# A recommender forward pass on one core: all crossed-feature entries fetched by indirect gathers, none looked up on TensorE

## The diff under test

The three entries that were looked up on chip are gathered like the others, so that GpSimd issues 32 single-value gathers behind the 48 row gathers. The on-chip crossed table with its load, split, row spread, one-hots, products and selections is gone. The crossed indices and the dense sum on VectorE move from block 0 to block 1; three of the one-hots of a block (the last two of field 6 and the one of field 7) are built behind the ReLU remainders of the block before, as they were for block 1 alone; the gather indices are clipped ahead of the looked-up ones; the low part of W2 is taken in two halves; the look-up of a block's second field moves behind the last layer 1 product of the block before. At the end, the sums are made without the second crossed part, which is added over all tiles as the last instruction.

```diff
-XROWS, XCOLS = VOCABS[CROSSES[0][0]], VOCABS[CROSSES[0][1]]
-XPAD = XCOLS + XCOLS % 2
-XCHUNKS = -(-XROWS // P)
-XTILES = 3
-XGROUPS = [range(t, min(t + BT, XTILES)) for t in range(0, XTILES, BT)]
...
-CROSSED = {(1, 3): [0], (2, 3): [1], (3, 1): [2]}
-CROSSED_TOGETHER = BT
...
@@ sync
-            sp.wait_ge(table_low, len(GROUPS))
-            sp.dma_start(cross_table, wc_rows).then_inc(cross_table_loaded, 16)
...
@@ gpsimd
-            nc.gpsimd.iota(col_id[:], pattern=[[1, XPAD]], base=0, channel_multiplier=0,
-                           allow_small_or_imprecise_dtypes=True).then_inc(col_id_ready, 1)
...
             pool.wait_ge(cross_index_ready, 1)
             for c in range(NX):
-                for t in range(XTILES if c == 0 else 0, TILES):
+                for t in range(TILES):
                     nc.gpsimd.indirect_dma_start(
                         out=cross[:, c, t:t + 1], out_offset=None, in_=wc[c],
                         in_offset=bass.IndirectOffsetOnAxis(ap=idx_cross[:, c, t:t + 1], axis=0),
@@ scalar
             for b in range(BLOCKS):
                 for m in range(M1):
                     relu1(b, m)
-                if b == 0:
-                    act.wait_ge(cross_table_loaded, 16)
-                    nc.scalar.copy(cross_hl[:, 0], cross_table).then_inc(cross_high, 1)
+                if 0 < b < BLOCKS - 1:
+                    looked(b + 1, 1)
                 relu2(b, 0)
                 if b + 1 < BLOCKS:
                     dense_high(b + 1)
                     looked(b + 1, 2)
                     looked(b + 1, 3)
-                if b == 0:
-                    for q in range(len(XGROUPS)):
-                        copy_row(q)
                 relu2(b, 1)
                 if b + 1 < BLOCKS:
                     looked(b + 1, 4)
@@ -484,7 +431,6 @@
                     turned_hi(b + 1, 1)
                     if b + 2 < BLOCKS:
                         looked(b + 2, 0)
-                        looked(b + 2, 1)
 
@@ vector
-                dve.wait_ge(cross_index_ready, 1)
-
-                step(nc.vector.tensor_scalar(cross_part[:], idx_cross[:, 0, :], -float(XCOLS // 2), 1.0 / XCOLS,
-                                             ALU.add, ALU.mult))
-                nc.vector.tensor_scalar(cross_row[:], cross_part[:], ROUND, -ROUND, ALU.add, ALU.add)\
-                    .then_inc(cross_row_ready, 1)
-                dve.wait_ge(cross_row_ready, 1)
-                step(nc.vector.scalar_tensor_tensor(out=cross_col[:], in0=cross_row[:], scalar=-float(XCOLS),
-                                                    in1=idx_cross[:, 0, :], op0=ALU.mult, op1=ALU.add))
-
-            def build_row_onehot(q):
-
-                dve.wait_ge(io_act, act_count(IO_AT["spread_row", q, 0]))
-                if q > 0:
-                    dve.wait_ge(io_full, IO_AT["crossed", XGROUPS[q][0] - 1, 0] + 1)
-                n = len(XGROUPS[q]) * P
-                for c in range(XCHUNKS):
-                    nc.vector.tensor_scalar(row_onehot[:, c, 0:n], row_bc[:, q * BLOCK:q * BLOCK + n],
-                                            row_id[:, c:c + 1], None, ALU.is_equal).then_inc(row_onehot_ready, 1)
-
-            def take_crossed(t):
-
-                use = ("crossed", t, 0)
-                dve.wait_ge(io_full, IO_AT[use] + 1)
-                if t == 0:
-                    dve.wait_ge(col_id_ready, 1)
-                else:
-
-                    dve.wait_ge(io_dve, dve_count(IO_AT["crossed", t - 1, 0]))
-                nc.vector.scalar_tensor_tensor(out=taken[:], in0=col_id[:], scalar=cross_col[:, t:t + 1],
-                                               in1=io_bank(use)[:, 0:XPAD], op0=ALU.is_equal, op1=ALU.mult,
-                                               accum_out=cross[:, 0, t:t + 1]).then_inc(io_dve, 1)
-
-            def take_tiles(b, place):
-                for t in crossed(b, place):
-                    take_crossed(t)
-                    if t % BT == BT - 1 and t + 1 < XTILES:
-                        build_row_onehot((t + 1) // BT)
 
...
             index_sum(idx_raw[:], 0, NF)
+
+            index_clip(idx_gather[:], 0, NG, gather_index_ready)
             index_clip(idx_look[:].rearrange("p b f s -> p (b f s)").rearrange("p (f t) -> p f t", t=TILES), NG, NF, look_index_ready)
-            index_clip(idx_gather[:], 0, NG, gather_index_ready)
             dve.wait_ge(row_id_ready, 1)
...
-            weight_low(w2_lo[:], w2_sb[:], w2_hi[:], w2_high, 1, w2_low)
+            for k in range(2):
+
+                if k:
+                    dve.wait_ge(w2_low, 1)
+                half = slice(k * M1 // 2, (k + 1) * M1 // 2)
+                weight_low(w2_lo[:, half], w2_sb[:, half], w2_hi[:, half], w2_high, 1, w2_low)
             build_onehot(1, 1)
             turned_lo(0, 0)
             build_onehot(1, 2, range(0, 2))
             for b in range(BLOCKS):
                 for m in range(M1):
                     relu_lo(b, m)
-                take_tiles(b, 3)
-                if b == 0:
-                    build_onehot(1, 2, range(2, CHUNKS[2]))
-                    build_onehot(1, 3)
+                if b + 1 < BLOCKS:
+                    build_onehot(b + 1, 2, range(2, CHUNKS[2]))
+                    build_onehot(b + 1, 3)
+                if b == 1:
                     cross_indices()
-                    dve.wait_ge(cross_high, 1)
-                    nc.vector.tensor_tensor(cross_hl[:, 1], cross_table, cross_hl[:, 0].bitcast(f32),
-                                            ALU.subtract).then_inc(cross_low, 1)
                     dense_sum()
                 if b + 1 < BLOCKS:
                     build_onehot(b + 1, 4)
-                if b == 0:
-                    build_row_onehot(0)
                 if b + 1 < BLOCKS:
                     dense_low(b + 1)
                     weigh_first(b)
-                    take_tiles(b + 1, 0)
                     turned_lo(b + 1, 0)
                     weigh_second(b)
-                    take_tiles(b + 1, 1)
                 if b + 2 < BLOCKS:
                     build_onehot(b + 2, 0)
                 if b + 1 < BLOCKS:
@@ -743,24 +649,23 @@
                     turned_lo(b + 1, 1)
                 if b + 2 < BLOCKS:
                     build_onehot(b + 2, 1)
-                if b + 1 < BLOCKS:
-                    take_tiles(b + 1, 2)
                 if b + 2 == BLOCKS:
                     add_rows()
                 if b + 2 < BLOCKS:
-                    build_onehot(b + 2, 2)
-                    build_onehot(b + 2, 3)
+                    build_onehot(b + 2, 2, range(0, 2))
 
             add_wide()
             weigh_first(BLOCKS - 1)
             weigh_second(BLOCKS - 1)
+            nc.vector.tensor_tensor(without_cross[:, 0:TILES - BT], wide_bias[:, 0:TILES - BT], deep[:], ALU.add)\
+                .then_inc(sum_ready, 1)
+            dve.wait_ge(last_done, 1)
+            nc.vector.tensor_tensor(without_cross[:, TILES - BT:], wide_bias[:, TILES - BT:],
+                                    io_bank(("last", BLOCKS - 1, 0))[:, 0:BT], ALU.add).then_inc(sum_ready, 1)
+
+            dve.wait_ge(sum_ready, 2)
             dve.wait_ge(cross_gathered[1], 16 * TILES)
-            step(nc.vector.tensor_tensor(wide_cross[:], wide_bias[:], cross[:, 1, :], ALU.add))
-            nc.vector.tensor_tensor(result[:, 0:TILES - BT], wide_cross[:, 0:TILES - BT], deep[:], ALU.add)\
-                .then_inc(result_ready, 1)
-            dve.wait_ge(last_done, 1)
-            nc.vector.tensor_tensor(result[:, TILES - BT:], wide_cross[:, TILES - BT:],
-                                    io_bank(("last", BLOCKS - 1, 0))[:, 0:BT], ALU.add).then_inc(result_ready, 1)
+            nc.vector.tensor_tensor(result[:], without_cross[:], cross[:, 1, :], ALU.add).then_inc(result_ready, 1)
 
@@ tensor
-            def spread_row(q):
-
-                use = ("spread_row", q, 0)
-                if q == 0:
-                    pe.wait_ge(cross_row_ready, 1)
-                io_free(use)
-                for k, t in enumerate(XGROUPS[q]):
-                    last = nc.tensor.matmul(io_bank(use)[:, k * P:(k + 1) * P],
-                                            cross_row[:, t:t + 1].to_broadcast([P, P]), ident16[:],
-                                            start=True, stop=True)
-                last.then_inc(io_full, 1)
-
-            def look_up_crossed(t):
-
-                use = ("crossed", t, 0)
-                io_free(use)
-                if t == 0:
-                    pe.wait_ge(cross_low, 1)
-                if t % BT == 0:
-                    pe.wait_ge(row_onehot_ready, XCHUNKS * (t // BT + 1))
-                for c in range(XCHUNKS):
-                    for part in range(2):
-                        ends = c + part == XCHUNKS
-                        last = nc.tensor.matmul(io_bank(use)[:, 0:XPAD],
-                                                      row_onehot[:, c, t % BT * P:(t % BT + 1) * P],
```

(60 more changed lines are left out.)

## What the kernel has to compute

```python
S, E, w = [s0..s7], [E0..E7], [w0..w7]     # vocabularies 125000, 25000, 12500, 375, 375, 1000, 500, 100; D = 64
wide = dense @ Wd_wide                      # dense is 2048 x 13
for si, wi in zip(S, w):
    wide = wide + wi[si]
wide = wide + wc0[S[3] * 375 + S[4]]        # first crossed part, 140625 x 1
wide = wide + wc1[S[5] * 500 + S[6]]        # second crossed part, 500000 x 1
deep_in = concatenate([dense @ Wd_deep] + [Ei[si] for Ei, si in zip(E, S)], axis=1)   # 2048 x 576
h = relu(deep_in @ W1)                      # 576 x 512
h = relu(h @ W2)                            # 512 x 256
return bias + h @ W3 + wide                 # all float32
```

## Baseline

| | |
|---|---|
| time, median of 3 runs | 114.96 us (114.87 to 115.24) |
| the profiled execution's own time | 114.74 us |
| its span in the profile | 113.0 us |
| PE (TensorE) busy | 109.6 us, 97% |
| PEld (weight loads) | 83.8 us, 74% |
| DVE (VectorE) | 79.8 us, 71% |
| ACT (ScalarE) | 57.1 us, 51% |
| POOL (GpSimd) | 79.0 us, 70% |
| chain that ended last | PE 97% |

### One profiled run, no edit

The page is one execution under the profiler, slowest core; times in us unless marked ns, Lnnn a source line. Parts: engine busy times, 40 slices in busy tenths (PEclk is TensorE's granted clock), DMA queues, the critical chain, the costliest instruction groups (busy, mean ns, idle before and its releaser), DMA issues.

```text
span 113.0 us, 1658 instructions
## 1 busy us (share of the span) xinstructions
PE 109.6 (97%) x565; PEld 83.8 (74%) x565; DVE 79.8 (71%) x184; ACT 57.1 (51%) x105; POOL 79.0 (70%) x88
## 2 busy tenths in 40 slices
PE   5999999999999999999999999999999999999992
PEld 2746775877887785888888885888888887788892
DVE  3699989968999994997998015998999006516350
ACT  5699999078593262249183262239274260408130
POOL 7577787777677777777777777777777777766000
PEclk9999999999999999999999999999999999999999
DMA  2798794459943334333344432000000000000000
GB/s 54 234 237 258 208 278 47 81 40 355 317 57 28 27 32 80 27 25 27 27 27 29 81 32 16 0 1 0 0 1 1 6 0 1 0 3 0 0 0 3
DMA packets 5240, 7.46 MB, mean 66 GB/s; under 512 B 2300, under 2 KB 2812, under 8 KB 5232
## 3 DMA queue, kind: packets, MB, share of 16 engines
q0 software_dynamic: 2464, 1.62, 17.5%
q1 hardware_dynamic: 2768, 5.74, 15.1%
HBM read 7.32 MB, written 0.03 MB: 65 GB/s over the span
## 4 chain that ended last, share of the span: by engine, by line
PE 97%; DVE 0%; issue 0%
PE l_ps L848 19%; PE l_ps L850 18%; PE l_ps L849 18%; PE io_ps L793 17%; PE io_ps L805 4%; PE l_ps L918 3%; PE io_ps L842 3%; PE io_ps L816 2%; PE io_ps L974 2%; PE l_ps L881 2%; PE io_ps L943 2%; PE l_ps L777 1%; PE l_ps L859 1%; PE l_ps L989 1%; PE l_ps L870 1%; PE l_ps L885 1%
## 5 line engine op out<-in xcount | busy, mean ns | idle before, releaser
L535 DVE TENSOR_SCALAR onehot<-idx_bc,row_id 128x512 fp32r<-128x512 f16 x76 | 39.3, 531 | 4.6 <-issue 2.7
L356 POOL DMA_INDIRECT x_pair<-in_rows_dram,idx_gather x32 | 33.7, 1052 | 9.8 <-issue 9.8
L364 POOL DMA_INDIRECT cross<-in_wc_dram,idx_cross x29 | 27.4, 944 | 8.8 <-issue 8.8
L848 PE MATMUL l_ps<-xt_hi,w_hi 128*128 128x512 f32 x56 | 22.5, 402 | 0.0
L849 PE MATMUL l_ps<-xt_lo,w_hi 128*128 128x512 f32 x56 | 22.1, 395 | 0.0
L850 PE MATMUL l_ps<-xt_hi,w_lo 128*128 128x512 f32 x56 | 22.1, 395 | 0.0
L793 PE MATMUL io_ps<-onehot,table_hl 128*128 128x512 f32 x76 | 20.8, 404 | 0.0
L356 POOL DMA_INDIRECT x_two<-in_rows_dram,idx_gather x16 | 15.8, 990 | 5.7 <-issue 4.6
L392 ACT CAST xt_hi<-io_ps 64x512 fp32r<-64x512 f32 x20 | 11.6, 578 | 14.4 <-PE io_ps L793 14.1
L793 PEld LDWEIGHTS io_ps<-onehot,table_hl 128*128 128x128 f32 x76 | 14.0, 188 | 5.3 <-DVE onehot L535 1.6
L422 ACT ACTIVATE h<-l_ps 128x512 f32<-128x512 f32 (+2 forms) x10 | 5.0, 511 | 20.2 <-PE l_ps L850 20.2
(11 more groups left out here) (106 smaller groups left out, 125.8 us busy)
## 6 DMA issues: line engine op xcount, KB each, us to landing
idx_bc<-idx_dram SPq DMA_DIRECT2D x3, 640.0 KB, 6.3
w_sb<-in_w_dram SPq DMA_DIRECT2D x4, 256.0 KB, 6.0
dense_x<-in_dense_x_dram SPq DMA_DIRECT2D x4, 154.0 KB
table<-in_wc_rows_dram SPq DMA_DIRECT2D x1, 564.0 KB, 4.5
x_pair<-in_rows_dram,idx_gather POOLq DMA_INDIRECT x32, 3.4
w_sb<-in_w_dram SPq DMA_DIRECT2D x1, 512.0 KB, 5.6
cross<-in_wc_dram,idx_cross POOLq DMA_INDIRECT x29, 2.3
x_two<-in_rows_dram,idx_gather POOLq DMA_INDIRECT x16, 3.3
```

The source lines that it names most:

```text
L356: nc.gpsimd.indirect_dma_start(out=x_two[:, t // 2, t % 2 * ROW:(t % 2 + 1) * ROW] if f == 2 else x_pair[:, t, f * ROW:(f + 1) * ROW], out ...
L364: nc.gpsimd.indirect_dma_start(out=cross[:, c, t:t + 1], out_offset=None, in_=wc[c], in_offset=bass.IndirectOffsetOnAxis(ap=idx_cross[:, c ...
L535: nc.vector.tensor_scalar(onehot[:, CHUNK0[i] + c, :], idx_bc[:, b % (BLOCKS - 1), i, :], row_id[:, c:c + 1], None, ALU.is_equal).then_inc ...
L848: nc.tensor.matmul(dst, w_hi, a_hi, start=start, stop=False)
```

## Timing with the edit

New time over old: 0.9805, so faster.

| | before | after |
|---|---|---|
| time, median of 10 runs each | 115.03 us (114.66 to 115.50) | 112.87 us (112.44 to 113.32) |
| ratio | | 0.9805, 95% interval 0.9783 to 0.9827 |
| span of the profiled execution | 113.0 us | 111.3 us |
| its own time | 114.74 us | 113.12 us |

What follows compares the result with a forecast made beforehand. GpSimd's gathers were to end the kernel: last start 106.3 us, landing 108.6, one 0.17 us addition, store about 108.9, plus 1.96, span 110.8; saving 2.2 of 113.0 us, so 114.96 becomes 112.8 us, range 112.1 to 113.8.

Steps and rivals of the forecast that it cites:

- the gathers, not TensorE, end the kernel: End of the kernel: last gather lands at 108.6 us, after TensorE's last product at about 107.5; time 112.8 us.
- The last gather's start: GpSimd's last crossed gather: 102.94 + 3 x 1.25 = 106.7 us, less 0.16 and perhaps 0.2, so 106.3 us.
- Three more gathers at 1.25 us: GpSimd's crossed gathers: three are added, one starting every 1.25 us, each landing 2.3 us after its start.
- the gather near 33 us: GpSimd gather stretched by the table subtraction: with that subtraction gone, perhaps 0.2 us is saved.
- TensorE's last product: End of TensorE's chain: last product added at about 107.5 us instead of 110.86, output issued about 107.9.
- The removed work: TensorE's eighteen crossed matmuls, 3.1 us at about 0.17 each; with the spread row and its switches, 3.4 us.
- The hidden part of the gain: End of the kernel: about 1 us of TensorE's gain is hidden because the gathers end later.
- The swap of the index clips: Start of the kernel: gather indices clipped ahead of the looked-up ones, 0.16 us earlier.
- The work moved to block 1: VectorE's cross indices and dense sum: done near 58 us, 10 us ahead of the first crossed gather, no time needed.
- The way to slower: TensorE stalls every block for one-hots, gathers stretch 0.06 us each, store passes 111.04 us: 115.5 us; slower given chance 0.02.
- the some tenths: Three one-hots of each next block, built behind the ReLU remainders: TensorE may lose some tenths, under its slack.
- The order of the last additions: After the last gather lands: one 0.17 us addition follows, store issued at about 108.9 us.

## Afterwards

### Why the prediction was right, and where it was off

**The main cause.** The crossed look-ups and the row spread kept TensorE busy for some 3.9 us in a kernel that TensorE ended. Without them, and without the gathers that replace them, the kernel took 112.04 us instead of 115.0: 2.96 us less, and in its trace the stretch between the first and the last block's ReLU remainder is 3.33 us shorter. With the three gathers it takes 112.87: they lengthen GpSimd's row of gathers, one every 1.25 us, until its last landing at about 109.1 us is what the final addition waits for (0.53 us of waiting in the trace), and 0.83 us of the gain is hidden behind it. That the end has moved from TensorE to GpSimd is shown from both sides: three further gathers left the kernel before at 114.95 us and lifted the kernel after to 116.27. A second part of the outcome comes from an edit that looks like a detail, the split of VectorE's subtraction for W2: with it taken back alone the kernel took 113.75 us, so 0.9 of the 2.2 us depend on it.

**The forecast that the gathers, not TensorE, end the kernel, at 112.8 us:** right, 112.87. The forecast built the end of each chain and took the later one, and both chains are there in the trace: last product added at 108.53, last gather landed at 109.12.

**The last gather's start, put at 106.3 us:** 106.80 in the profiled run, 106.2 and 106.6 in two runs that changed only the order of short VectorE instructions. Three more gathers at 1.25 us was right. So was the gather near 33 us that was to get 0.2 us shorter when the table's subtraction went (1.15 us to 0.94). The rest came out near by luck, since terms that the forecast put at nothing cancel:

- The subtraction for W2, split in two by the change, let the gather beside it, the 13th, end sooner: it took 1.36 us instead of 1.89. From this gather to the first crossed one it takes 45.70 us instead of 46.60, 0.9 us less where the forecast counted 0.2.
- The 13th gather starts 18.22 us after the first in the profiled run, 17.54 before. This is in the main not the change's doing: the 7th gather, near 12.5 us, took 1.88 us in this run and 1.09 before, but 1.09 to 1.48 in the five runs that varied the kernel after, and 1.49 in the kernel before with three more gathers.
- From the first crossed gather to the last it takes 39.08 us, where 31 times the distance before makes 38.72. Two of them, at 67.7 and 86.7 us, took 1.15 and 1.07 us beside VectorE's multiply-adds.

The first crossed gather thus starts at 67.72 instead of 67.97, 0.25 us earlier where the forecast counted 0.36. The Trainium skill (SBUF — State Buffer, "Who interferes with whom") says that a VectorE instruction with two inputs in SBUF contends with a GpSimd instruction that reads SBUF; the 1.89 and 1.36 us agree. The same section infers that such a subtraction leaves descriptor generation for DMAs alone. These gathers read their indices from SBUF, and they were held up all the same, so for them the measurement decides.

**TensorE's last product, put at 107.5 us with about 1 us hidden:** it came at 108.53, and at 107.91 with three gathers fewer. The removed work was sized well: from the first block's ReLU remainder to the last block's, the run with three gathers fewer took 72.19 us and the kernel before 75.52, 3.33 us less against 3.4 forecast. What was missed lies at the ends. The first block's remainder started at 27.77 us in the profiled run of the kernel after instead of 27.09; 0.13 us of this is a later landing of the indices, 0.47 a longer wait of VectorE near 11 us for broadcast indices. It differs from run to run: 27.16 to 27.54 in the five runs that varied the kernel after, 27.25 in the kernel before with three more gathers. In the last block of the kernel after, 0.34 us more went where VectorE's multiply-add started late beside a gather (2.93 us from its ReLU to the last product, against 2.59 in the kernel before and in the run with three gathers fewer). This delay did not reach the end: even with it the product was added before the last gather landed at 109.12. The forecast had taken TensorE's chain outside the removed work as fixed. The hidden part of the gain, put at 1 us, was 0.83.

**The swap of the index clips, put at 0.16 us:** 0.16 us in the trace; 112.95 us (one run) with it undone.

**The work moved to block 1, put at no cost:** right; the crossed indices were ready at 56.6 us and the first crossed gather started at 67.72. **The way to slower,** TensorE stalling for the later one-hots: it did not come. TensorE's weight loads waited 1.0 us in all for one-hots, against 1.6 before, and the 3.33 us of 3.4 leave no more than 0.1 us for the some tenths that TensorE might have lost to them. The gathers did not stretch either: from the first to the last they start every 1.30 us on average, before and after. The sum of that way was wrong too: 0.06 us on each of 80 gathers makes 4.8 us and some 117.6 us, on the 32 crossed ones 1.9 us and some 114.7, and neither is the 115.5 given.

**The order of the last additions:** the forecast counted one addition behind the last gather. With the old order the way from the last gather to the store was 2.85 us instead of 2.62; the time, 113.01 us, does not differ clearly from 112.87.

### What to carry to other kernels

When work moves from the engine that ends the kernel to one with slack, write down when each of the two chains will end and forecast the later one; 3.0 us were taken from TensorE here, and 2.2 arrived. Once the other engine ends the kernel, delays on it that cost nothing before are worth looking for: splitting one long VectorE subtraction beside a gather gave 0.9 us, which the forecast had put at nothing. A total that comes out right does not show that each term was. Check slack by adding work to the slack engine: three extra gathers cost 0.0 us in one kernel and 3.4 in the other.

### What the runs showed of the hardware that was not expected

- A gather of 128 rows is issued in 0.94 us with 0.30 us to the next, single values and rows of 65 alike. Beside a VectorE subtraction of two SBUF tiles it takes longer: 1.89 us beside one of 1024 columns (1.21 us), 1.36 beside two of 512 with a wait between them. The gather ends 0.81 us after the end of the whole subtraction (23.63 against 22.82) and 0.83 us after the end of the first half (23.38 against 22.55); the second half, from 22.59 to 23.28, did not hold it. Beside one-hots made by one comparison it stays at 0.94 in most places, but the gather near 45 us took 1.20 in the kernel after, and 1.12 to 1.19 in four of its variants, with nothing but one-hots beside it on VectorE; why is not shown.
- In the last block, VectorE's multiply-add of 256 columns starts 0.10 us after its ReLU has ended when no gather is being issued (105.81 after 105.71, with three gathers fewer), and 0.48 us after it when one is (106.46 after 105.98), just before that issue ends at 106.50; it is 0.46 to 0.48 us in three more traces. The other way round, with the subtraction for W2 whole, the multiply-add started first (105.75), and the gather that started at 105.93 took 1.13 us. The Trainium skill (SBUF — State Buffer, "SBUF: two separate sides") calls the pair of ports that VectorE and GpSimd share an exclusive lock. The late starts would fit that, but the multiply-add of 512 columns in the trace of the kernel after started at 104.93 in the midst of an issue (104.29 to 105.23) and only 0.14 us after its ReLU. So the rule alone does not tell which instruction is held up, and this stays open.
